# Slicing softmax stored dense, multiplied in 64-row products, and a new order of the stages

### Which function is being tuned?

```python
fx = (x @ W_fx.T + b_fx).reshape(B, N, H, P).transpose(0, 2, 1, 3)   # H = 8 heads, P = 64, N = 64 nodes
xm = (x @ W_x.T + b_x).reshape(B, N, H, P).transpose(0, 2, 1, 3)
sw = softmax((xm @ W_slice.T + b_slice) / temp, axis=-1)             # G = 64 slices
snorm = sw.sum(2)
st = einsum('bhnc,bhng->bhgc', fx, sw) / (snorm + 1e-05)[..., None]  # nodes -> slices
ot = _hydra(st, ...)                                                 # projection, convolution, scan, gate, projection
out = einsum('bhgc,bhng->bhnc', ot, sw)                              # slices -> nodes
return out @ out_w.T + out_b
```

### What does the change do?

Fe writes one dense tile `sw` (128 rows, 8 heads of 64 slices) by one VectorE instruction, and GpSimd's half and the clearing stage Wz go. Fb and Se take 64-row products, one for each graph and head. Ft transposes by 64-row products with the identity into one PSUM bank, and ScalarE copies that bank once in place of two copies. Se writes one bank for each graph, and ScalarE copies the two halves by two instructions. All order strings are new; the tensor engine's warm-up products (Hot) are 38 in place of 40 and more spread out.

```diff
 FIRST_ORDER = {
-    "tensor": """Hot-12 Hot-1 Hot-1 K1 A3 A4 A6 Hot-7 A7 A8 Hot-6 P0-0 Hot-8 Hot-3 A14 A15 Hot-2 H-0 A3' H-1 Y-0 H-2 Y-1 A18 H-3
+    "tensor": """Hot-2 Hot-2 Hot-2 Hot-2 Hot-2 K1 Hot-2 Hot-1 Hot-1 A3 A4 Hot-2 Hot-2 A6 Hot-3 A7 A8 Hot-2 Hot-2 Hot-2 Hot-2
+        Hot-2 Hot-2 Hot-2 Hot-3 A14 A15 Hot-2 H-0 P0-0 A3' H-1 A4' H-2 A6' Y-0 Y-1 A7' A18 A8' A19 H-3 Y-2 H-4 A14' H-5
...
 LAST_ORDER = {
-    "tensor": """Fa-0 Fa-1 Fa-2 Fb-0 C3' C4' Fc-0 Fb-1 Fa-3 Ft-0 C6' Fc-1 Ft-1 C8' Fb-2 Ft-2 Fc-2 Fb-3 C12' Fc-3 Fa-0' DT Fa-1'
+    "tensor": """Fa-0 Fa-1 C3' C4' Fb-0 C6' Fa-2 C8' Fb-1 Fc-0 Ft-0 Fa-3 Ft-1 Fb-2 Fc-1 Ft-2 Fb-3 Fc-2 C12' Fc-3 Ft-3 Fa-0' DT
...
-    "gpsimd": """C1' Fe-0 Fe-1 Fe-2 Fe-3 C10' Fe-0' Fe-1' Pd-0 Fe-2' Fe-3' Sb-0 Pd-1 Sb-1 Pd-2 Pd-3 Sq-0 Sb-2 Sb-3 Sq-1 Sq-2 Sq-3
+    "gpsimd": """C1' C10' Pd-0 Pd-1 Pd-2 Sb-0 Sb-1 Sb-2 Sq-0 Pd-3 Sb-3 Sq-1 Sq-2 Pd-0' Pd-1' Sq-3 Sb-0' Pd-2' Sb-1' Pd-3' Sb-2'
...
-    "vector": """C0' C1' Fa-0 Wz-0 C2' C4' Fa-1 Fe-0 Wz-1 Fe-1 Fb-0 Fa-2 C5' Fc-0 Fb-1 Fa-3 C7' Fe-2 Fe-3 Fb-2 C9' Fc-1 C10' C11'
+    "vector": """C0' C4' C1' Fa-0 C2' Fa-1 Fe-0 C5' Fe-1 C7' Fb-0 Fa-2 Fb-1 Fc-0 C9' Fe-2 C10' Fa-3 Fb-2 Fe-3 Fc-1 C11' Fb-3 Fc-2
...
 # tensor, Fb
-                pe.wait_ge(s.swbd, T + 1)
-                pe.wait_ge(s.swbd0, T + 1)
+                pe.wait_ge(s.sw, T + 1)
...
                         last = pe.matmul(b_st[h // 4][half_rows(b), (h % 4) * HPW:(h % 4 + 1) * HPW],
-                                         m.swbd[t % 2][:, h, b, :], m.fx[t % 2][:, h, :], start=True, stop=True)
+                                         m.sw[t % 2][half_rows(b), h, :], m.fx[t % 2][half_rows(b), h, :], start=True,
+                                         stop=True)
 # tensor, Ft
                 for h in range(HEADS):
-                    last = pe.transpose(b_st[h // 4][:, (h % 4) * P:(h % 4 + 1) * P],
-                                        m.swbd[t % 2][:, h, :, :].rearrange("p b g -> p (b g)"), m.ident[:])
+                    for b in range(2):
+                        rows = half_rows(b)
+                        last = pe.matmul(b_st[0][rows, h * NODES:(h + 1) * NODES], m.sw[t % 2][rows, h, :], m.ident[rows, rows],
+                                         start=True, stop=True)
 # tensor, Sd
-                after(pe, s.ot, T)
+                after(pe, s.fT, T)
 # tensor, Se
-                for h in range(HEADS):
-                    side = slice(h % 2 * HP, h % 2 * HP + HP)
-                    last = pe.matmul(b_fT[side, h // 2 * P:(h // 2 + 1) * P], m.ot[t % 2][:, h * HP:(h + 1) * HP],
-                                     m.swT[g % 2][t][:, h, :], start=True, stop=True)
+                for pair in range(HEADS // 2):
+                    for turn in range(2):
+                        for b in range(2):
+                            h, rows = 2 * pair + (b + turn) % 2, half_rows(b)
+                            last = pe.matmul(b_fT[b][half_rows(h % 2), pair * NODES:(pair + 1) * NODES],
+                                             m.ot[t % 2][rows, h * HP:(h + 1) * HP], m.swT[g % 2][t][rows, h, :],
+                                             start=True, stop=True)
 # scalar, Ft
-                for half in range(2):
-                    last = act.copy(m.swT[g % 2][t][:, 4 * half:4 * half + 4, :],
-                                    b_st[half][:].rearrange("p (h c) -> p h c", c=P))
-                last.then_inc(s.swT, 1)
+                act.copy(m.swT[g % 2][t][:], b_st[0][:].rearrange("p (h c) -> p h c", c=NODES)).then_inc(s.swT, 1)
 # scalar, Se
-                act.copy(m.fT[t % 2], b_fT[:]).then_inc(s.fT, 1)
+                for b in range(2):
+                    last = act.copy(m.fT[t % 2].rearrange("p (k b j) -> p k b j", b=2, j=NODES)[:, :, b, :],
+                                    b_fT[b][:, 0:HEADS // 2 * NODES].rearrange("p (k j) -> p k j", j=NODES))
+                last.then_inc(s.fT, 1)
 # gpsimd, Fe
-                pool.tensor_tensor(m.swbd[t % 2][0:NODES, :, 0, :], by_head(m.em[t % 2][:])[0:NODES],
-                                   spread(m.rden[:])[0:NODES], ALU.mult).then_inc(s.swbd0, 1)
 # vector, Fe
-                after(dve, s.swbd0, T)
...
-                dve.tensor_tensor(m.swbd[t % 2][NODES:, :, 1, :], by_head(m.em[t % 2][:])[NODES:],
-                                  spread(m.rden[:])[NODES:], ALU.mult).then_inc(s.swbd, 1)
+                dve.tensor_tensor(m.sw[t % 2][:], by_head(m.em[t % 2][:]), spread(m.rden[:]), ALU.mult).then_inc(s.sw, 1)
 # vector, Wz
-                dve.memset(buf[0:NODES, :, 1, :], 0.0)
-                dve.memset(buf[NODES:, :, 0, :], 0.0)
```

More of the change, by code:

```diff
@@ L99 @@
-    "sync": """K0 K1 W-0 W-1 K2 K3 P6-0 W-2 P1-0 P6-1 P0-0 P5-0 W-3 P5-1 W-4 W-5 W-6 W-7 W-8 P6-2 P7-0 P1-1 P5-2 P5-3 P6-3""",
+    "tensor": """Hot-2 Hot-2 Hot-2 Hot-2 Hot-2 K1 Hot-2 Hot-1 Hot-1 A3 A4 Hot-2 Hot-2 A6 Hot-3 A7 A8 Hot-2 Hot-2 Hot-2 Hot-2
+        Hot-2 Hot-2 Hot-2 Hot-3 A14 A15 Hot-2 H-0 P0-0 A3' H-1 A4' H-2 A6' Y-0 Y-1 A7' A18 A8' A19 H-3 Y-2 H-4 A14' H-5
+        Y-3 A15' H-6 Y-4 H-7 Y-5 Y-6 H-8 Y-7 H-0' Y-8 A18' H-1' A19' Y-0' H-2' Y-1' C3 H-3' C4 Y-2' H-4' C6 Y-3' C8 H-5'
+        Y-4' H-6' Y-5' H-7' Y-6' H-8' Y-7' C12 Y-8'""",
@@ new lines @@
+    "scalar": """K0 A3 E6 A6 A7 A10 P6-0 A14 P3-0 A15 A16 P6-1 H-0 A3' H-1 H-2 A6' E6' P4-0 A7' A18 P3-1 P2-0 M0 A10' H-3 H-4
+        A14' H-5 A15' H-6 A16' H-7 P5-0 H-8 P6-2 H-0' A18' H-1' P5-1 P3-2 M0' H-2' C3 H-3' C6 C7 H-4' H-5' C8 H-6' P5-2
+        H-7' H-8' P5-3 C12 P6-3""",
+    "gpsimd": """P1-0 P1-1 P1-2 P1-3 K0 P1-4 A1 P0-0 W-0 A12 A1' W-1 W-2 P1-5 P0-1 P6-0 P6-1 W-3 W-4 A12' W-5 W-6 W-7 W-8 C1 P5-0
+        P6-2 C10 P5-1 P4-0 Z0 P5-2 P5-3 P6-3""",
+    "vector": """K0 A0 A1 A2 K1 A4 A5 A7 W-0 A9 A4' A11 B11 A12 A13 A0' A1' A16 A15 P1-0 A17 A2' W-1 P1-4 W-2 L-0 P1-1 L-1 A5'
+        R-0 C4 W-3 L-2 P3-0 R-1 W-4 A7' A9' W-5 M2 T-0 A11' B11' A12' L-3 T-1 A13' L-4 W-6 T-2 L-5 P2-0 P3-1 W-7 T-3
+        A16' L-6 W-8 T-4 A17' A15' R-0' L-7 T-5 T-6 P1-2 L-8 R-1' T-7 L-0' T-8 C0 C1 L-1' C2 M2' T-0' L-2' C5 L-3' T-1'
+        C7 T-2' P1-3 L-4' T-3' L-5' C9 T-4' C10 L-6' T-5' L-7' T-6' C11 L-8' C12 T-7' T-8'""",
@@ L100 @@
+    "sync": """K0 K2 K1 P0-0 W-0 P6-0 P6-1 P1-0 K3 P5-0 W-1 W-2 W-3 W-4 W-5 P6-2 P5-1 P6-3 W-6 W-7 W-8 P5-2 P7-0 P1-1 P5-3""",
 }
@@ L1004 @@
 LAST_ORDER = {
-    "tensor": """Fa-0 Fa-1 Fa-2 Fb-0 C3' C4' Fc-0 Fb-1 Fa-3 Ft-0 C6' Fc-1 Ft-1 C8' Fb-2 Ft-2 Fc-2 Fb-3 C12' Fc-3 Fa-0' DT Fa-1'
[L1006 to L1015, removed]
-        Sd-2' Se-2' Sd-3' Se-3'""",
@@ L1017 @@
-    "gpsimd": """C1' Fe-0 Fe-1 Fe-2 Fe-3 C10' Fe-0' Fe-1' Pd-0 Fe-2' Fe-3' Sb-0 Pd-1 Sb-1 Pd-2 Pd-3 Sq-0 Sb-2 Sb-3 Sq-1 Sq-2 Sq-3
-        Sb-0' Pd-0' Pd-1' Pd-2' Sb-1' Pd-3' Sb-2' Sq-0' Sb-3' Sq-1' Sq-2' Sq-3'""",
-    "vector": """C0' C1' Fa-0 Wz-0 C2' C4' Fa-1 Fe-0 Wz-1 Fe-1 Fb-0 Fa-2 C5' Fc-0 Fb-1 Fa-3 C7' Fe-2 Fe-3 Fb-2 C9' Fc-1 C10' C11'
[L1020 to L1023, removed]
+    "tensor": """Fa-0 Fa-1 C3' C4' Fb-0 C6' Fa-2 C8' Fb-1 Fc-0 Ft-0 Fa-3 Ft-1 Fb-2 Fc-1 Ft-2 Fb-3 Fc-2 C12' Fc-3 Ft-3 Fa-0' DT
+        Fa-1' X-0 X-1 Fb-0' X-2 Fa-2' X-3 X-4 Fb-1' Fc-0' Fa-3' Ft-0' Ft-1' Sx-0 Sm-0 Fb-2' DA Fc-1' Sm-1 Sx-1 Ft-2'
+        Sm-2 Sx-2 Fc-2' Sx-3 Fb-3' Z-0 Ft-3' Fc-3' Sm-3 Sa-0 Z-1 Z-2 Sa-1 DT' Sb-0 Z-3 Sa-2 Sb-1 Sc-0 X-0' X-1' Sa-3
+        Sb-2 Sc-1 Sd-0 X-2' Se-0 X-3' Sg-0 Sd-1 Sc-2 X-4' Se-1 DA' Sb-3 Sd-2 Sc-3 Sx-0' Sx-1' Sa-0' Sm-0' Se-2 Sm-1'
+        Sx-2' Sx-3' Sd-3 Sg-1 Sa-1' Se-3 Sg-2 Sm-2' Sg-3 Z-0' Sb-0' Z-1' Sc-0' Sa-2' Sb-1' Z-2' Sc-1' Sd-0' Sb-2' Se-0'
+        Sa-3' Sm-3' Sc-2' Sd-1' Sg-0' Se-1' Z-3' Sb-3' Sd-2' Sc-3' Se-2' Sg-1' Sd-3' Sg-2' Se-3' Sg-3'""",
@@ new lines @@
+    "scalar": """Fa-0 Fe-0 C3' Fe-1 Fa-1 C6' C7' Fa-2 C8' Fc-0 Fe-2 Ft-0 Ft-1 Fa-3 Fe-3 Fc-1 Ft-2 Fc-2 C12' Fc-3 Fa-0' DT Fe-0'
+        Ft-3 X-0 Fa-1' X-1 Xs-0 Fe-1' X-2 Fa-2' Xs-1 Xs-2 X-3 De Fe-2' Fc-0' X-4 Ft-0' Xs-3 Xs-4 Fa-3' Ft-1' Fe-3' DA
+        Fc-1' Sx-0 Sx-1 Ft-2' Fc-2' Sx-2 Sx-3 Ft-3' Fc-3' Z-0 Z-1 Z-2 Z-3 DT' Sc-0 X-0' X-1' Sq-0 Sq-1 Sc-1 Sd-0 Xs-0'
+        X-2' Sq-2 Xs-1' Se-0 Xs-2' X-3' De' Sd-1 Sc-2 X-4' Se-1 DA' Xs-3' Xs-4' Sc-3 Sd-2 Sx-0' Sx-1' Sq-3 Se-2 Sd-3
+        Se-3 Sx-2' Sx-3' Z-0' Sc-0' Z-1' Z-2' Sq-0' Sq-1' Sc-1' Sd-0' Se-0' Sc-2' Sd-1' Se-1' Z-3' Sq-2' Sq-3' Sc-3'
+        Sd-2' Se-2' Sd-3' Se-3'""",
@@ new lines @@
+    "gpsimd": """C1' C10' Pd-0 Pd-1 Pd-2 Sb-0 Sb-1 Sb-2 Sq-0 Pd-3 Sb-3 Sq-1 Sq-2 Pd-0' Pd-1' Sq-3 Sb-0' Pd-2' Sb-1' Pd-3' Sb-2'
+        Sq-0' Sq-1' Sb-3' Sq-2' Sq-3'""",
+    "vector": """C0' C4' C1' Fa-0 C2' Fa-1 Fe-0 C5' Fe-1 C7' Fb-0 Fa-2 Fb-1 Fc-0 C9' Fe-2 C10' Fa-3 Fb-2 Fe-3 Fc-1 C11' Fb-3 Fc-2
+        C12' Fc-3 Fa-0' DT Fa-1' D1 Fe-0' X-0 D2 X-1 Fb-0' X-2 Fa-2' Fe-1' X-3 Fb-1' Fc-0' Fa-3' X-4 Fe-2' D3 Sm-0 Fb-2'
+        Sm-1 Fc-1' Fe-3' Fc-2' Fb-3' Sm-2 Fc-3' Sm-3 Sa-0 Sa-1 DT' Sy-0 Sa-2 D1' Sy-1 Sc-0 X-0' X-1' D2' Sc-1 Sy-2 X-2'
+        Sa-3 D3' Sg-0 Sc-2 X-3' X-4' Sy-3 Sc-3 Sm-0' Sa-0' Sg-1 Sm-1' Sg-2 Sm-2' Sg-3 Sa-1' Sy-0' Sc-0' Sy-1' Sa-2'
```

(21 more changed lines are left out.)

### What does the profiler show before the change?

One profiled execution on the slowest core, in us unless ns is written; L12 is line 12 of the kernel. 1 busy time (PEld: TensorE's weight loads), 2 busy tenths in 40 slices (PEclk: granted clock), 3 DMA queues, 4 the chain that ended last, 5 costly groups with the idle time before them and its releaser, 6 DMA issues.

```text
span 322.4 us, 7410 instructions; the slowest of 8 cores (318.8 to 322.4 us)
## 1 busy us (share of the span) xinstructions
PE 285.7 (89%) x2857; PEld 188.7 (59%) x2894; DVE 244.1 (76%) x624; ACT 204.0 (63%) x366; POOL 100.6 (31%) x113
## 2 busy tenths in 40 slices
PE   7778799889989999896576599989999999999996
PEld 3444385866766658674255365485555466666564
DVE  5385887889999684897998789984979984699520
ACT  1400999999999999995357385894246564322331
POOL 5340722427604004314213123132071214533210
PEclk9976999999999999999999999999999999999999
DMA  4993162030141000000000000000000000000000
GB/s 106 207 243 87 59 212 66 11 124 2 35 127 57 2 3 2 1 2 0 2 0 3 0 2 19 0 8 2 1 2 18 0 5 14 16 11 2 8 12 16
DMA packets 8618, 12.00 MB, mean 37 GB/s; under 512 B 3771, under 2 KB 5317, under 8 KB 8582
## 3 DMA queue, kind: packets, MB, share of 16 engines
q1 hardware_dynamic: 8582, 11.51, 13.1%
HBM read 10.62 MB, written 0.52 MB: 35 GB/s over the span
## 4 chain that ended last, share of the span: by engine, by line
PE 31%; DVE 12%; issue 5%; POOL 2%; ACT 1%; SPq 1%; DMA 1%; ACTq 0%; POOLq 0%; DVEq 0%
PE bank L1062 6%; PE bank L1063 6%; PE bank L1061 5%; PE bank L1242 2%; PE bank L1285 2%; PE bank L1299 2%; POOL swbd L1425 1%; PE bank L1222 1%; PE bank L1259 1%; PE bank L1191 1%; DVE cv L1555 1%; DVE U L1492 1%; DVE rowmax_d L1458 1%; SPq L1648 1%; PE bank L1126 1%
## 5 line engine op out<-in xcount | busy, mean ns | idle before, releaser
L743 DVE TENSOR_TENSOR g_lo<-bank,g_hi 128x512 bf16<-128x512 f32 x72 | 46.5, 682 | 9.4 <-ACT bank L643 9.0
L642 ACT ACTIVATE g_hi<-bank,b 128x512 bf16<-128x512 f32 x72 | 51.2, 711 | 1.7 <-PE bank L526 1.2
L539 PE MATMUL bank<-w_hi,g_hi 128*128 128x128 bf16 x288 | 49.1, 219 | 0.7 <-DVE g_lo L743 0.5
L643 ACT ACTIVATE bank<-bank,b 128x512 f32<-128x512 f32 x72 | 49.6, 689 | 0.0
L541 PE MATMUL bank<-w_hi,g_lo 128*128 128x128 bf16 x288 | 49.1, 219 | 0.0
L540 PE MATMUL bank<-w_lo,g_hi 128*128 128x128 bf16 x288 | 49.1, 219 | 0.0
L539 PEld LDWEIGHTS bank<-w_hi,g_hi 128*128 128x128 bf16 x288 | 28.2, 98 | 2.3 <-DVE g_lo L743 0.8
L525 PE MATMUL bank<-h2lo,w_hi 128*128 128x512 bf16 x71 | 26.9, 379 | 2.9 <-DVE g_lo L743 2.2
L540 PEld LDWEIGHTS bank<-w_lo,g_hi 128*128 128x128 bf16 x288 | 28.2, 98 | 1.2
L541 PEld LDWEIGHTS bank<-w_hi,g_lo 128*128 128x128 bf16 x288 | 28.2, 98 | 0.0
L425 POOL TENSOR_TENSOR w_lo<-w_stage,w_hi 128x1024 bf16<-128x1024 f32 x9 | 19.5, 2173 | 25.6 <-DVE w_hi L876 25.4
(11 more groups left out here) (295 smaller groups left out, 702.8 us busy)
## 6 DMA issues: line engine op xcount, KB each, us to landing
w_stage<-in_experts SPq DMA_DIRECT2D x9, 512.0 KB, 4.3
inw_stage<-in_in_wT SPq DMA_DIRECT2D x4, 584.0 KB, 6.5
wo_stage<-in_hy_outT SPq DMA_DIRECT2D x4, 256.0 KB, 5.2
X<-in_x SPq DMA_DIRECT2D x2, 256.0 KB, 5.2
out_x<-X SPq DMA_DIRECT2D x8, 64.0 KB, 1.6
adj_a<-in_adj SPq DMA_DIRECT2D x1, 256.0 KB, 4.0
W_x<-in_W_x SPq DMA_DIRECT2D x1, 256.0 KB
adj_c<-in_adj SPq DMA_DIRECT2D x1, 256.0 KB, 7.5
```

Source lines behind the costliest of these rows:

```text
L539: pe.matmul(out, m.g_hi[e % 3][:, k, tok(t)], m.w_hi[:, e, d], start=(k == 0), stop=False)
L642: act.activation(m.g_hi[e % 3][:, k, :], psH[k][:], ACT.Gelu, bias=bias)
L643: act.activation(psH[k][:], psH[k][:], ACT.Gelu, bias=bias).then_inc(c.gelu, 1)
L743: dve.tensor_tensor(m.g_lo[e % 3][:, k, :], psH[k][:], m.g_hi[e % 3][:, k, :], ALU.subtract).then_inc(p.lo, 1)
```

### How fast was the old version?

| | us |
|---|---|
| median of 3 timed runs (lowest to highest) | 326.64 (323.52 to 326.77) |
| the profiled execution's own time | 324.1 |
| its span on the slowest core | 322.4 |
| TensorE matmul busy | 285.7 (89%) |
| VectorE busy | 244.1 (76%) |
| ScalarE busy | 204.0 (63%) |
| GpSimd busy | 100.6 (31%) |

### What did the forecast say?

From about 190 us the slicing block was taken as bound by TensorE, with room only at phase two's start. Gains of 1.9 + 1.0 + 1.0 - 0.8 = 3.1 us plus 1.5 for order made 4.6: 322.0 from 326.64, range 316.5 to 328.0.

### Did it help?

Slower: a run takes 1.5% more time than it did.

The changed kernel takes 331.15 us (median of 4 runs, 327.42 to 333.77), the kernel before 326.27 us on the same chip (323.52 to 326.77). The ratio is 1.0151, 95% interval 1.0091 to 1.0212: slower by 1.5%.

The account below looks back on a forecast made before the run.

Parts of the forecast that it names:

- the term for the new order: Start of the second attention's chain: it begins earlier, where 6.4 us of TensorE lie idle; 1.5 us counted as gain.
- Se was put at no change: Se on TensorE: 16 instructions before and 32 short ones after, counted as no change in time.
- The other terms of the form: Dense softmax in phase two: gains of 1.9, 1.0 and 1.0 us, less 0.8 us of Ft, give 3.1 us.
- GpSimd's wait: Softmax in phase two: GpSimd's half goes, and with it TensorE's wait for it, 1.9 us gained.
- the memsets: Start of phase two: four memsets of 0.49 us go, 1.9 us of VectorE, of which half, 1.0 us, counted.
- the earlier buffers: ScalarE in phase two: one copy fewer a tile, a split copy in Se more, buffers free earlier; 1.0 us counted.
- Ft's 0.8: Ft on TensorE: transposes become products, 1.05 to 1.15 us a tile, 0.8 us more over eight tiles.
- The other side of the forecast: New orders delay expert stage or slicing chain, and TensorE waits in Se: about 5 us lost, 331 us; slower 0.14.
- its second reason: Se: shorter buffers' turns make TensorE wait for two copies; part of the about 5 us lost on the other side.

### Why was the prediction wrong?

The forecast was 322.0 us, faster by 1.4%, with a range to 328; the kernel took 331.15 us against 326.27, slower by 1.5% (1.0091 to 1.0212).

**The main cause is TensorE's clock.** The new orders leave TensorE idle in places where it was busy, and the granted clock then falls to half, 1.2 GHz, on some cores, while the work behind is bound by TensorE. In phase two 2.8 of the 10 us from 200 to 210 are idle, and on three of eight cores the clock drops there (0.50 from 210 to 220 us on one); near 270 us, behind further waits, it drops on five. The slowest core is the time, so it suffices that the falls meet one. Filling the waits of phase two with 82 small TensorE products that nobody reads, no chain being shortened, took the ratio to the kernel before from 1.0151 to 1.0036 (0.9997 to 1.0075); no core fell near 210 us any more, and three still did near 270. Over five traced executions with this phase two, the time that each core lost to the clock there runs from 0 to 8.6 us, and with it taken off, the cores agree within 1.6 us.

In phase one TensorE idles 3.5 us before the router's input is ready, and the first expert products take 634 ns in place of 379; the last expert product starts at 150.0 us in place of 147.1 on the middle core. With 16 more warm-up products in that wait it started at 147.5, but the kernel's time, 329.78 us, is not clearly below 331.15. So that phase one's orders cost time is shown, and how much of it is the clock is read from traces only. With phase one's orders put back and phase two's waits filled, the kernel took 322.03 us against 325.73, 1.1% faster (0.9801 to 0.9971).

**The step that failed is the term for the new order** in the sum, set down as 1.5 us gained because the second attention's chain begins earlier, where TensorE lay idle. The chain did move: on cores at full clock TensorE's idle time in the first 42 us behind the last expert product fell from 14.1 to 8.6 us. But behind that it rose from 4.7 to 10.4, so the sum went from 18.8 to 19.0, and form and order together saved no idle time. The forecast did not ask what new waits the order would open, nor at which clock the work behind them would run, and that cost the rest: about 2.9 us in phase one on the middle core, and in phase two 2.6 to 4.6 us for one fall and about 7 for two, on the cores that had them (read where phase one's orders were put back alone). The window that the term was taken from had a granted clock of 1.00 and gave no warning; on six of the eight cores of the same profile the clock had fallen between 150 and 190 us.

**Se was put at no change, and saved 3.1 us.** Its products for eight tiles took 8.8 us before and 5.7 after. Before, each used 128 rows and 64 columns of the array; after, each uses 64 rows and 64 columns, and the four that follow each other lie on its four quarters. Fb, whose products use only the two diagonal quarters, stayed at 1.15 us a tile. The Trainium skill, page "TensorEngine Tiling (Array Packing)", section "64×64 Mode (4 tiles)", lists four such tiles; the trace agrees, with 0.7 us for 32 instructions on four quarters and 1.15 us on two.

**The other terms of the form** held for single instructions and not as time. Ft went from 1.05 to 1.15 us a tile as forecast, VectorE's softmax instruction took 691 ns on 128 rows after 689 on 64, GpSimd's share and TensorE's wait for it went, and half of ScalarE's copies of the transposed softmax. But GpSimd's wait, the memsets and the earlier buffers were counted as 3.9 us of TensorE's idle time saved, and that sum did not fall at all: 18.8 and 19.0 us. The single output bank brought a wait of its own, 2.4 us of TensorE for ScalarE's copy, after 1.9 us for GpSimd. In all, phase two took 171.1 to 171.7 us from the last expert product to the end where no filler stood and the clock held, and 173.3 before: about 2 us gained, where form and order together were to bring 4.6. They came from TensorE having less to do, Se's 3.1 us less Ft's 0.8, and not from any term that the forecast counted as gain. So it is a coincidence that the kernel with phase one's orders put back and the fillers took 322.03 us, the forecast's number. The kernel before has falls of its own, and what it would gain from fillers is not known, as it was not run with them; nor was the dense form with the old order of phase two.

**The other side of the forecast** named 331 us, which is the time that came, with a chance of 0.14 for slower. Its reason, delays in the expert stage and in the slicing chain, was right for where the time went and silent on the clock; its second reason, TensorE waiting for Se's two copies, had no part: one such wait of 0.8 us stands in the trace, after 0.7 before. So the match in the number is luck in part.

### What carries over to other kernels?

When a change of order is judged, look at the column of the granted clock beside the busy time: a gap costs its own length and, if the clock falls behind it, more of the bound work that follows: here a fall behind waits of about 2 us in 10 cost a core 4.6 us more than a core with the same waits whose clock held. And look at where waits go: idle time won at the start of a stage can come back later in it, so count it over the whole stage. Where the engine that bounds the kernel has short waits in a row in a busy stretch, let it do work that nobody reads in them, and test an order with and without such fillers before calling the order bad. On eight cores compare the spans of all: a loss that hits some cores only, in a stage of equal work, is a reason to look at the clock before the program.
